# Half of the first layer's shared expert moved behind the block loop

**Profiler page.** One profiled execution on the slowest core, in us unless ns is written; L12 is line 12 of the kernel. 1 busy time (PEld: TensorE's weight loads), 2 busy tenths in 40 slices (PEclk: granted clock), 3 DMA queues, 4 the chain that ended last, 5 costly groups with the idle time before them and its releaser, 6 DMA issues.

```text
span 348.3 us, 6358 instructions
## 1 busy us (share of the span) xinstructions
PE 260.2 (75%) x1815; PEld 187.6 (54%) x1815; DVE 245.2 (70%) x800; ACT 168.0 (48%) x433; POOL 156.8 (45%) x248
## 2 busy tenths in 40 slices
PE   1827637999991788988999999988469089999900
PEld 0627525999980355544333333557257059999700
DVE  8787593788876971757899998458576018888725
ACT  3477431556553156457666677773523015655400
POOL 7207880476665003302767754310037704777620
PEclk9976865999996599998999999999859559999955
DMA  7996829155512507992533300000002261456037
GB/s 255 400 361 222 307 95 298 44 151 148 166 35 71 172 25 196 239 269 83 125 94 91 93 2 3 2 2 0 0 32 107 93 194 44 153 153 205 18 114 247
DMA packets 30472, 46.23 MB, mean 133 GB/s; under 512 B 5391, under 2 KB 23573, under 8 KB 30056
## 3 DMA queue, kind: packets, MB, share of 16 engines
q1 hardware_dynamic: 24776, 33.97, 31.5%
q0 software_dynamic: 5664, 11.87, 11.0%
HBM read 27.98 MB, written 20.61 MB: 140 GB/s over the span
## 4 chain that ended last, share of the span: by engine, by line
PE 44%; DVE 19%; DMA 11%; POOL 10%; issue 9%; ACT 4%; SPq 1%; POOLq 0%; DVEq 0%; ACTq 0%
PE bank L314 16%; PE bank L1074 6%; POOL slots_x L566 5%; PE bank L1037 5%; PE bank L1050 4%; POOL results L577 3%; PE bank L321 3%; PE bank L969 3%; DVE bank L1458 3%; DVE wl L1230 3%; DMA results<-ysb,xp 3%; DMA yg<-results 2%; DMA w_raw<-in_experts 2%; PE bank L878 2%; DVE xn L1245 2%
## 5 line engine op out<-in xcount | busy, mean ns | idle before, releaser
L577 POOL DMA_INDIRECT results<-ysb,xp x62 | 60.9, 983 | 51.5 <-issue 35.6
L1458 DVE CUSTOM_DVE_ANT_0 bank<-bank,dec 128x512 f32<-128x512 f32 (+3 forms) x128 | 60.1, 518 | 12.8 <-PE bank L1037 11.9
L842 ACT ACTIVATE ct<-bank 128x512 f32<-128x512 f32 (+1 forms) x96 | 44.7, 518 | 17.4 <-PE bank L1050 16.5
L566 POOL DMA_INDIRECT slots_x<-xn,slot x32 | 33.8, 1056 | 33.2 <-DVE slot L1307 24.2
L314 PE MATMUL bank<-wh,xT_h 128*128 x124 | 41.6, 336 | 1.5 <-DVE xT_l L1357 1.5
L722 ACT ACTIVATE xT_h<-bank 128x256 fp32r<-128x256 f32 x62 | 23.8, 385 | 38.7 <-PE bank L969 36.8
L623 POOL TENSOR_SCALAR_AFFINE_SELECT ct<-ct 128x256 f32<-128x256 f32 x64 | 24.7, 407 | 39.5 <-ACT ct L842 39.3
L676 ACT ACTIVATE sg<-bank 128x128 f32<-128x128 f32 x78 | 21.6, 277 | 38.0 <-PE bank L314 38.0
L1330 DVE TENSOR_TENSOR hm<-sg,bank 128x128 f32<-128x128 f32 x78 | 22.4, 287 | 24.8 <-ACT sg L676 24.7
L1357 DVE TENSOR_TENSOR xT_l<-bank,xT_h 128x256 fp32r<-128x256 f32 x62 | 26.3, 424 | 18.7 <-ACT xT_h L722 18.7
L1037 PE MATMUL bank<-stk_q,stk_k 96*128 96x512 bf16 (+3 forms) x128 | 34.3, 310 | 2.4 <-DMA stk_q<-parts_d 0.9
(11 more groups left out here) (188 smaller groups left out, 665.9 us busy)
## 6 DMA issues: line engine op xcount, KB each, us to landing
xp<-slots_x SPq DMA_DIRECT2D x30, 257.0 KB, 2.9
w_raw<-in_experts SPq DMA_DIRECT2D x17, 384.0 KB, 7.5
yg<-results SPq DMA_DIRECT2D x16, 256.0 KB, 4.8
slots_x<-zeros SPq DMA_DIRECT2D x2, 1285.0 KB, 11.4
parts_d<-part SPq DMA_DIRECT2D x6, 384.0 KB, 5.0
stk_k<-parts_d SPq DMA_DIRECT2D x8, 192.0 KB, 3.8
stk_q<-parts_d POOLq DMA_DIRECT2D x8, 192.0 KB, 4.4
slots_x<-zeros SPq DMA_DIRECT2D x1, 1413.5 KB, 7.2
```

What stands on the lines that cost most here:

```text
L566: pool.indirect_dma_start(slots_x, where, xn[:, t, :], None)\
L577: pool.indirect_dma_start(results, where, ysb[c % RING][:], None, bounds_check=4 * N - 1, oob_is_err=False).then_inc(s_ys[c % RING], 16)
L842: act.activation(ct[n % 6][:, a:b], bank[2 + i][:, 0:b - a], ACT.Exp).then_inc(s_exp, 1)
L1458: dve.tensor_tensor_reduce(s_i, s_i, dec[:, SEQ - w:SEQ], 1.0, NEG, ALU.add, ALU.max, mmax[g % 2][:, n % G * QT + i:n % G * QT + i + 1])\
```

**Old kernel.**

| | before |
|---|---|
| time, median of 3 runs | 348.5 us |
| span of the profiled execution | 348.3 us |
| TensorE busy | 260.2 us (75%) |
| VectorE busy | 245.2 us (70%) |
| ScalarE busy | 168.0 us (48%) |
| GpSimd busy | 156.8 us (45%) |
| `xp<-slots_x` load, issue to landing, median | 2.9 us |
| `yg<-results` load, issue to landing, median | 4.8 us |

**Computes.**

```python
def _L0_ffn_ref(x, Wr, bias, Wg, Wu, Wd, sWg, sWu, sWd):      # 16 experts, 256 -> 128 -> 256, TOPK = 2
    logits = xt @ Wr.T + bias
    topk_val, topk_idx = jax.lax.top_k(jax.nn.softmax(logits), TOPK)
    w = topk_val / (jnp.sum(topk_val) + EPS)
    y = jnp.einsum('tei,eih->teh', jax.nn.silu(g) * u, Wd)   # g, u: xt through Wg, Wu of each expert
    routed = jnp.einsum('tke,tk,teh->th', oh, w, y)
    shared = jax.nn.silu(xt @ sWg) * (xt @ sWu) @ sWd
    return routed + shared
...
x = x + 0.5 * _L0_ffn_ref(_layernorm(x), ...)
x = x + _L0_attn_ref(_layernorm(x), ...)
x = x + 0.5 * _L0_ffn_ref(_layernorm(x), ...)
```

**Change tried.** In the first layer (`AHEAD[0]` is 4) only row tiles 0 to 3 of the shared expert run ahead of the block loop; row tiles 4 to 7 run behind it, on all three engines, ahead of the splits of `wa`, the bias rows and `combine`. In the second layer (`AHEAD[1]` is `NT`, 8) the order stays. The splits of the experts' weights keep their order and are dealt out over fewer steps.

```diff
+        AHEAD = (4, NT)
...ScalarE
-                for i in range(NT + 2):
-                    if i < NT:
-                        hidden(f * NJ + i, (f * NJ + i) % 2, i < 2 and not f)
-                    if 0 <= i - 1 < NT:
-                        hidden_high(f * NJ + i - 1, (f * NJ + i - 1) % 2, i - 1 < 2 and not f)
-                    if f == 0 and EARLY + i <= E:
-                        split_high(EARLY + i)
+                def shared(lo, hi, j0):
+                    for i in range(lo, hi + 2):
+                        j = j0 + i - lo
+                        if i < hi:
+                            hidden(j, j % 2, j < 2)
+                        if lo <= i - 1 < hi:
+                            hidden_high(j - 1, (j - 1) % 2, j - 1 < 2)
+                        if f == 0 and lo == 0:
+                            for q in highs[i]:
+                                split_high(q)
+
+                highs = [(8,), (9,), (10,), (11,), (12, 13), (14, 15, 16)]
+                shared(0, AHEAD[f], f * NJ)
+                j0 = f * NJ + AHEAD[f]
...
                 over_blocks(step)
+                if AHEAD[f] < NT:
+                    shared(AHEAD[f], NT, j0 + NB)
                 if f == 0:
                     for j in range(3):
...TensorE
+                def shared(lo, hi, j0):
+                    for i in range(lo, hi + 2):
+                        j = j0 + i - lo
+                        if i < hi:
+                            gate_up(j, j % 2, j < 2, rows(i), w_s)
+                        if lo <= i - 1 < hi:
+                            hidden_turn(j - 1, (j - 1) % 2, j - 1 < 2)
+                        if lo <= i - 2 < hi:
+                            if i - 2 - lo >= 2:
+                                pe.wait_ge(s_ysh, f * NT + i - 3)
+                            elif lo:
+                                pe.wait_ge(s_ye, f * NB + NB + i - 3 - lo)
+                            down(j - 2, j % 2, lambda b: (wh, wl)[b][:, E, KT * GU:WE])
+
+                j0 = f * NJ
+                shared(0, AHEAD[f], j0)
+                j0 += AHEAD[f]
+                pe.wait_ge(s_ysh, f * NT + AHEAD[f])
...
                 over_blocks(step)
+                if AHEAD[f] < NT:
+                    shared(AHEAD[f], NT, j0 + NB)
...VectorE
-                    if f == 0:
-                        for q in (i + 1,) if i < 6 else (2 * i - 5, 2 * i - 4):
-                            split_low(q)
+                lows = [(1,), (2,), (3,), (4, 5), (6, 7), (8, 9), (10, 11, 12, 13, 14, 15, 16)]
+
+                def shared(lo, hi, j0):
+                    for i in range(lo, hi + 3):
+                        j = j0 + i - lo
+                        if i < hi:
+                            times_up(j, j % 2, j < 2)
+                        if lo <= i - 1 < hi:
+                            hidden_low(j - 1, (j - 1) % 2)
+                        if lo <= i - 3 < hi:
+                            dve.wait_ge(s_y, j - 2)
+                            dve.scalar_tensor_tensor(out=res[:, i - 3, :], in0=bank[6 + (j - 3) % 2][:, 0:D], scalar=0.5,
+                                                     in1=res[:, i - 3, :], op0=ALU.mult, op1=ALU.add).then_inc(s_ysh, 1)
+                        if f == 0 and lo == 0:
+                            for q in lows[i]:
+                                split_low(q)
+
+                shared(0, AHEAD[f], f * NJ)
+                j0 = f * NJ + AHEAD[f]
...
                 over_blocks(step)
+                if AHEAD[f] < NT:
+                    shared(AHEAD[f], NT, j0 + NB)
                 dve.wait_ge(s_ysh, NT * (f + 1))
```

More of the change, by code:

```diff
@@ L716, in step @@
                 def step(b, live):
-                    j = f * NJ + NT + b
+                    j = j0 + b
                     if live[0]:
@@ L957, in step @@
                 def step(b, live):
-                    j, n = f * NJ + NT + b, f * NB + b
+                    j, n = j0 + b, f * NB + b
                     if b % RING == 0 and b < NB:
```

**Forecast.** VectorE was taken to bound the kernel ahead of the first layer's loop and behind it. With 1.5 us gained in front and 7.4 plus 4.7 us behind, the combination comes 3.5 us later, 3.0 arriving: 351.5 us, range 348.3 to 354.5.

**Outcome.** The kernel now needs 1.9% more time.

| | before | after |
|---|---|---|
| time, median of 5 runs | 347.77 us | 352.73 us |
| lowest and highest | 345.41 to 349.64 us | 352.51 to 355.91 us |
| ratio to before | 1 | 1.0192, 95% interval 1.0146 to 1.0238 |
| span of the profiled execution | 348.3 us | 354.2 us |
| busy: TensorE, VectorE, ScalarE, GpSimd | 260.2, 245.2, 168.0, 156.8 us | 256.9, 245.8, 168.5, 160.1 us |

The kernel is slower by 5.0 us in the medians. The profiled execution after the change is the longest of its five (355.91 us); the other four lie between 352.51 and 352.95 us.

A forecast was written before the change was run, and what follows sets the result against it.

The forecast's parts named there:

- The tail's size: Behind the first layer's block loop: four tiles 7.4 us, then 4.7 us of VectorE work; combination at 115.9 us against 112.37.
- That part of the delay is taken up later: After the first combination: most of its 3.5 us delay arrives at the end, taken as 3.0 us.
- the front's gain of 1.5 us: Ahead of the first layer's loop: four tiles fewer free about 4 us of VectorE; slot-row loads limit the gain to 1.5.
- The other side: Behind the loop: four tiles drain in 5 us, attention's waits for stored parts absorb the rest; time ends at 347.5 us.

**Why the prediction was right on the time, and wrong on the front.**

**The main cause.** The loss is the tail behind the first layer's block loop. The gap between the last block's copy and the first combination looked like room for four shared tiles, but VectorE filled 4.7 us of it with the low halves of the attention weights and the bias rows. With the tiles ahead of them, the three pieces follow one another: the gap grew from 6.65 us (6.63 in a second trace) to 11.14 us, and to 11.15 and 11.18 in two variants that only break up a row of low halves ahead of the loop. With the four tiles left out it was 6.64 us and the kernel took 1.0045 of the time before, against 1.0192: 1.47%, some 5 us, is the tail's, about the 4.5 us by which the gap grew. In a second pair, both with short copies out of PSUM between the last low halves, leaving the tiles out took the ratio from 1.0175 to 1.0028, the same 1.47%. With the tiles kept and only the bias rows moved ahead of the loop the gap was 8.34 us and the ratio 1.0058.

**The tail's size** was foreseen nearly right: 7.4 us for the four tiles and 4.7 us for the work behind them, 5.0 us more than before. Measured were 7.0 us for the tiles (106.95 to 113.91), the same 4.7 us, and 4.5 us more in the gap. Its parts were less right than their sum, and that is luck: the first tile was put at 4 us and took 5.0 (to 111.94), and the other three were put at 3.4 us more and took 2.0.

**That part of the delay is taken up later** was forecast at 0.5 us (3.0 of 3.5 were to arrive). From the first combination to the end of the span it is 235.9 and 235.2 us in the two traces of the kernel before, 235.6 in the changed kernel, and 234.4 to 236.3 in five variants of it. That spread is too wide to confirm or exclude 0.5 us; a delay of 4.5 us, the tail's, is not taken up.

**The step that failed is the front's gain of 1.5 us.** It was to come from TensorE's wait for the last low halves ahead of the loop, and it rested on the time at which the slot rows are requested (52.03 us), taken as fixed. That wait did go, but the request itself moved back. It waits for GpSimd's scatters, and a scatter that meets low halves in a row takes longer: up to 1.8 us instead of 0.97 beside a pair, and in two traces 6.1 us beside six. In the changed kernel's trace the request came at 55.84 us, in four variants without so long a scatter at 52.24 to 53.45 us, against 51.85 and 52.03 us in two traces of the kernel before. So TensorE changed one wait for another. The 1.5 us were also read from a single trace: in the second one of the kernel before, the low halves were done at 52.22 us instead of 53.80, the first transpose waited for the slot rows already and came at 54.84 us, and nothing was left to gain. With the tiles left out the front alone took 1.0045 of the time before (1.0009 to 1.0081), and 1.0028 (1.0001 to 1.0055) with breaks between the low halves: a loss of 1.0 to 1.6 us where a gain of 1.5 was forecast. How much of it is the long scatter, and where the rest arises, stays open: in the four traces without a long scatter the first transpose came at 55.59 to 56.13 us, between the 54.84 and 56.41 of the two traces before.

**The sum.** Forecast were 1.5 us gained and 5.0 lost, 0.5 of it taken up later: 3.0 us slower. Measured are 1.0 to 1.6 us lost ahead of the loop and 4.5 behind it, 5.5 to 6.1 us together; the medians differ by 5.0 us, and the ratio of 1.0192 is 6.7 us, 5.1 to 8.3 by its interval. The time of 352.73 us lies 1.2 us above the forecast 351.5, but the forecast was laid on 348.5 us, the median of the first three runs, and five gave 347.77; as a difference it is 2.0 us short by the medians and 3.7 by the ratio. That the time still fell inside the range is owed to the tail, which was foreseen, and to a range of 6.2 us. Of the three outcomes the one that came, slower by over 1%, had 0.43, a little less than within 1%. The long scatter, which the changed kernel's trace shows at once, is not the main cause: with short copies out of PSUM between the low halves, and no scatter over 1.77 us in the trace, the ratio stayed at 1.0175.

**The other side** was a tail drained in 5 us and a delay absorbed by attention's waits. Neither happened: the tiles took 7.0 us, and with the bias rows out of the tail the whole time fell by 2.6 us as the gap fell by 2.8, so the delay had not been absorbed.

**What to carry to other kernels.**

Before work is moved into a gap, read that gap on every engine that the work needs: a gap that ends with a load on one engine may be filled on another by work that the program sets behind yours, and then all of it comes in a row. A time that you take as a bound (here the request of the slot rows) has producers of its own; ask whether the change alters their neighbours as well. Where executions of one kernel differ by 4 us, don't explain a median by the one trace you have: look for the stretch in a second trace.

**What the runs showed of the hardware.**

A scatter issued by GpSimd took 0.97 us by its median. Where it started just behind the start of the second of two low halves on VectorE (subtractions of two SBUF operands, 0.94 us each) it took 1.74 to 1.77 us in the changed kernel and its variants, and ended 0.83 or 0.84 us behind the end of that low half. In two traces it started in a row of such instructions and ended only behind all of them: 6.11 us, to 48.88 us, 0.84 us behind the end of the last low half at 48.04; and 6.09 us, to 47.68, 0.83 us behind the end at 46.85. That both ends follow VectorE's by the same time as the short ones speaks against transfers in the DMA queues as the reason. In a third trace, with a row of seven of them, a scatter in the same place took 1.77 us. What decides between the two wasn't found. In three traces with a break of 0.4 us behind every second low half no scatter took over 1.77 us, which, after the third trace, can be chance.

By the Trainium skill (SBUF — State Buffer, SBUF: two separate sides) a VectorE instruction with two SBUF inputs and a GpSimd instruction that reads SBUF take the same ports, and the one that starts second waits for the whole of the other. The traces agree for one low half: the scatter takes its rows and offsets from SBUF, and its end follows the end of the low half by 0.83 or 0.84 us. The waits of 6.1 us, through six low halves, are longer than one instruction. By the Trainium skill (SBUF — State Buffer, Who interferes with whom) VectorE's operations on two tensors didn't stall a DMA in a probe; for this indirect scatter, with 6.11 us, the measurement decides.

The block loop itself took two lengths, counted from the first transpose to the start of the last copy: 46.9 us in three traces, with and without the change, and 48.4 to 49.3 us in the other five, also with and without it. TensorE's granted clock goes with them. At the first transpose it was 0.50 in all eight traces (its lower level, 1.2 GHz), behind a wait of TensorE of 4.9 to 18.7 us and six filler products. In the three short loops it rose to 1.00 (2.4 GHz) 1.1 to 1.6 us behind the first transpose, in the five long ones 4.5 to 6.6 us behind it. Until then each block takes longer: from the transposes of the third block to those of the fourth it was 1.92 us at 0.50 (59.50 to 61.42, first trace of the kernel before) and 1.04 us at 1.00 (57.28 to 58.32, second trace). This is part of why executions of one kernel lie up to 4 us apart; what makes the clock rise sooner or later wasn't found, and the change isn't shown to alter it.
